# LSTM and spectral feed-forward on eight cores: the opening reordered, the bias spread into more banks, and the first weights loaded in larger transfers

### Which function is being tuned?

```python
def _lstm(input_seq, w, u, bias):
    x_proj = einsum('sbi,ih->sbh', input_seq, w) + bias
    def step(carry, xp_t):
        h_prev, c_prev = carry
        g = xp_t + h_prev @ u                 # 4 gates of 512 columns: I, F, O, C
        gates = sigmoid(g[:, :3 * H]); c_cand = tanh(g[:, 3 * H:])
        ...
        c = fg * c_prev + ig * c_cand
        h = og * tanh(c)
        return (h, c), h

def _ffn(x, w_freq_real, w_freq_imag, bias):
    x_freq = fft(x, axis=-1)
    return real(ifft(einsum('bnd,do->bno', x_freq, complex(w_freq_real, w_freq_imag)))) + bias

x = x + layernorm(_lstm(layernorm(x), w, u, bias))
x = x + layernorm(_ffn(layernorm(x), w_freq_real, w_freq_imag, ffn_bias))
```

### Which lines change?

x(0) is turned ahead of the bias spreads. The low part of the bias is subtracted on GpSimd, behind x(0)'s power, instead of on VectorE ahead of x(0)'s normalization. The bias of C, I and O is spread twice, into step 0's bank and into step 1's, so step 1 needs no seed for them; `bias_all` is copied from the second bank. C's and I's weights come in transfers of two row blocks (512 KB), x(1) ahead of the first, and are still split one block at a time. C's products run step 0 first and then step 1, the spreads of O and F between the first of them. Blank products: 9 and 1 to begin with instead of 7 and 1, and the two later ones go.

```diff
-        SPREAD_BANK = {C: F, I: Y_BANK, O: X2_BANK, F: O}
+        SPREAD_BANKS = {C: (F, C), I: (Y_BANK, I), O: (X2_BANK, O), F: (H_BANK,)}
...
+    def transfers(load):
+
+        return [slice(0, 2), slice(2, 4)]
...
-        WARM_PRODUCTS = 7
+        WARM_PRODUCTS = 9
...
             load_x(0)
-            load_piece(("w", C), 0)
             load_x(1)
-            for n in range(1, KC):
-                load_piece(("w", C), n)
+            load(("w", C))
             load(("w", I))
...
             def first_c_parts():
-                pe.wait_ge(bias_ready, SPREAD_ORDER.index(C) + 1)
                 pe.wait_ge(first_half_hi_ready, 1)
                 pe.wait_ge(x_hi_ready, 1)
-                c_products(0, 0)
+                first_c_products(0, "high", [0])
+                first_c_products(0, "low w", [0])
+                spread_bias(O)
+                pe.wait_ge(x_lo_ready, 1)
+                first_c_products(0, "low x", [0])
+                spread_bias(F)
                 turn_x(1)
-                c_products(0, 1)
-                c_products(0, 2)
-                pe.wait_ge(seeded[C], 1)
+                first_c_products(0, "high", [1])
+                first_c_products(0, "low x", [1])
+                first_c_products(0, "low w", [1])
+                for k in (2, 3):
+                    first_c_products(0, "high", [k])
+                    first_c_products(0, "low x", [k])
+                first_c_products(0, "low w", [2, 3], last=True).then_inc(x_done, 1)
+                pe.wait_ge(bias_ready, SPREAD_ORDER.index(C) + 1)
                 pe.wait_ge(x_hi_ready, 2)
...
+                first_c_products(1, "high", range(KC))
+                first_c_products(1, "low w", range(KC))
                 pe.wait_ge(x_lo_ready, 2)
...
+                first_c_products(1, "low x", range(KC), last=True).then_inc(x_done, 1)
...
             def spread_bias(g):
-                bank, row = psum[:, SPREAD_BANK[g], :], pick[:, COLUMN_OF_GATE[g], :]
-                pe.matmul(bank, row, bias_split[:], start=True, stop=True).then_inc(bias_spread, 1)
+                for bank in SPREAD_BANKS[g]:
+                    pe.matmul(psum[:, bank, :], pick[:, COLUMN_OF_GATE[g], :], bias_split[:], start=True, stop=True
+                              ).then_inc(bias_spread, 1)
...
             fill(WARM_PRODUCTS, H_BANK)
+            pe.wait_ge(ident_ready, 1)
+            turn_first_x()
             pe.wait_ge(pick_ready, 1)
             pe.wait_ge(bias_hi_ready, 2)
             pe.wait_ge(bias_lo_ready, 1)
             spread_bias(C)
             spread_bias(I)
-            fill(1, H_BANK)
-            pe.wait_ge(ident_ready, 1)
-            turn_first_x()
-            spread_bias(O)
-            blank_products(I).then_inc(banks_opened, 1)
-            spread_bias(F)
             first_c_parts()
...
# ScalarE
-            keep_bias(C)
             weight_hi(("w", C), 0)
             first_x_hi()
             weight_hi(("w", C), 1)
-            seed(1, C)
             weight_hi(("w", C), 2)
+            weight_hi(("w", C), 3)
             x_hi(1)
+            keep_bias(C)
             keep_bias(I)
-            weight_hi(("w", C), 3)
-            seed(1, I)
...
             gate(0, C)
-            seed(1, O)
...
# VectorE
             x_stats(0)
-            dve.wait_ge(bias_hi_ready, 1)
-            dve.tensor_sub(bias_split[LO_ROWS], bias_row[LO_ROWS], bias_split.bitcast(F32)[LO_ROWS]
-                           ).then_inc(bias_lo_ready, 1)
             x_norm(0)
             x_stats(1)
+            weight_lo(("w", C), 0)
             x_lo(0)
-            weight_lo(("w", C), 0)
             x_norm(1)
             weight_lo(("w", C), 1)
             weight_lo(("w", C), 2)
+            weight_lo(("w", C), 3)
             x_lo(1)
-            weight_lo(("w", C), 3)
...
# GpSimd
             rstd_x(0)
+            pool.wait_ge(x_rstd_ready, 1)
+            pool.wait_ge(bias_hi_ready, 1)
+            pool.tensor_tensor(bias_split[LO_ROWS], bias_row[LO_ROWS], bias_split.bitcast(F32)[LO_ROWS], ALU.subtract
+                               ).then_inc(bias_lo_ready, 1)
+            pool.wait_ge(bias_lo_ready, 1)
             rstd_x(1)
```

More of the change, by code:

```diff
@@ L86, in seed_count @@
         assert t > 0
-        if g in (C, I) and t > 1:
-            return 1 if t == 2 else t - 1
-        return t
+        if g == F:
+            return t
+        return t - 1 if g == O or t == 2 else t - 2
     W_GATES = [C, I, O, F]
@@ L129, in build @@
         HI_ROWS, LO_ROWS = slice(0, 4), slice(32, 36)
-        SPREAD_BANK = {C: F, I: Y_BANK, O: X2_BANK, F: O}
+        SPREAD_BANKS = {C: (F, C), I: (Y_BANK, I), O: (X2_BANK, O), F: (H_BANK,)}
+        SPREADS = sum(len(banks) for banks in SPREAD_BANKS.values())
         M_BANKS = (X_BANK, X2_BANK, Y_BANK, H_BANK)
@@ L257, in build @@
         x_loaded = [sem(f"x_loaded{t}") for t in range(T)]
-        first_loaded = [sem(f"first_loaded{k}") for k in range(KC)]
+        first_loaded = [sem(f"first_loaded{k}") for k in range(len(transfers(WEIGHTS[0])))]
         weight_loaded = {(load, n): sem(f"loaded_{load[0]}{load[1]}_{n}") for load in WEIGHTS[1:]
-                         for n in range(len(pieces(load)))}
+                         for n in range(len(transfers(load)))}
         spectrum_loaded = [sem(f"spectrum_loaded{r}") for r in range(2)]
@@ L317, in build @@
         x_done = sem("x_done")
-        banks_opened = sem("banks_opened")
         seeded = {bank: sem(f"seeded{bank}") for bank in (C, I, F, O, X2_BANK, Y_BANK)}
@@ L387, in wait_loaded @@
         def wait_loaded(eng, load, piece):
[L389 to L392, removed]
+            rows = pieces(load)[piece]
+            n = next(n for n, ks in enumerate(transfers(load)) if ks.start <= rows.start < ks.stop)
+            eng.wait_ge(first_loaded[n] if load == WEIGHTS[0] else weight_loaded[load, n], 16)
         def by_quarter(row):
@@ L423, in load_piece @@
             def load_piece(load, n):
-                ks, place = pieces(load)[n], raw_of[load[0]][load[1]]
-                pair = (w if load[0] == "w" else u)[COLUMN_OF_GATE[load[1]], ks.start // 2]
-                source = pair.rearrange("p (k n) -> p k n", k=2)[:, ks.start % 2:ks.start % 2 + ks.stop - ks.start, :]
+                ks, place = transfers(load)[n], raw_of[load[0]][load[1]]
+                source = (w if load[0] == "w" else u)[COLUMN_OF_GATE[load[1]], n].rearrange("p (k n) -> p k n", k=2)
                 loaded = first_loaded[n] if load == WEIGHTS[0] else weight_loaded[load, n]
@@ L431, in load @@
             def load(load):
-                for n in range(len(pieces(load))):
+                for n in range(len(transfers(load))):
                     load_piece(load, n)
             def load_spectrum(r):
-                sp.wait_ge(bias_spread, len(SPREAD_ORDER))
+                sp.wait_ge(bias_spread, SPREADS)
                 sp.dma_start(stage[r][:], spectrum[r]).then_inc(spectrum_loaded[r], 16)
@@ L539, in wait_opened @@
             def wait_opened(t, g):
-                if t == 0:
+                if t == 1 and g != F:
                     pe.wait_ge(bias_ready, SPREAD_ORDER.index(g) + 1)
-                else:
+                elif t > 0:
                     pe.wait_ge(seeded[bank_of(t, g)], seed_count(t, g))
@@ L607, in x_part, with first_c_products @@
                 mm.then_inc(x_done, 1)
-            def c_products(t, k, last=False):
+            def first_c_products(t, kind, ks, last=False):
                 bank = psum[:, bank_of(t, C), :]
[L612 to L618, removed]
+                left = left_lo[t] if kind == "low x" else left_hi[t]
+                right = w_lo[C] if kind == "low w" else w_hi[C]
+                for k in ks:
+                    if kind == "low w":
+                        wait_split(("w", C), k)
+                    else:
+                        wait_split_hi(("w", C), k)
+                    mm = add_to(bank, left[:, k, :], right[:, k, :], last=last and k == ks[-1])
+                return mm
@@ L620, in first_c_parts @@
             def first_c_parts():
-                pe.wait_ge(bias_ready, SPREAD_ORDER.index(C) + 1)
                 pe.wait_ge(first_half_hi_ready, 1)
                 pe.wait_ge(x_hi_ready, 1)
-                c_products(0, 0)
-                turn_x(1)
-                c_products(0, 1)
-                c_products(0, 2)
-                pe.wait_ge(seeded[C], 1)
-                pe.wait_ge(x_hi_ready, 2)
-                bank = psum[:, bank_of(1, C), :]
-                for k in range(KC // 2):
-                    add_to(bank, left_hi[1][:, k, :], w_hi[C][:, k, :])
@@ L634, in first_c_parts @@
-                for k in range(KC // 2):
-                    add_to(bank, left_hi[1][:, k, :], w_lo[C][:, k, :])
-                pe.wait_ge(x_lo_ready, 2)
[L637 to L641, removed]
+                first_c_products(0, "high", [0])
+                first_c_products(0, "low w", [0])
@@ L732, in spread_bias @@
```

(13 more changed lines are left out.)

### Where does the old version spend its time?

The page is one execution under the profiler, slowest core; times in us unless marked ns, Lnnn a source line. Parts: engine busy times, 40 slices in busy tenths (PEclk is TensorE's granted clock), DMA queues, the critical chain, the costliest instruction groups (busy, mean ns, idle before and its releaser), DMA issues.

```text
span 210.3 us, 2756 instructions; the slowest of 8 cores (208.6 to 210.3 us)
## 1 busy us (share of the span) xinstructions
PE 201.9 (96%) x918; PEld 167.0 (79%) x918; DVE 151.9 (72%) x338; ACT 93.3 (44%) x155; POOL 33.9 (16%) x56
## 2 busy tenths in 40 slices
PE   7799999999999999999999999999999999999990
PEld 4578888888889888888888888888888888888880
DVE  3587489979993997998943999179970588135984
ACT  3786698525766203547006451064313551136060
POOL 4201000501001140000400044001610023001274
PEclk9999999999999999999999999999999999999997
DMA  5999999800220023530342132513334011310015
GB/s 132 243 371 326 321 330 358 296 14 3 75 75 0 3 84 99 166 100 2 103 137 62 50 117 87 139 60 98 105 112 140 0 51 50 104 49 0 0 40 210
DMA packets 18320, 24.78 MB, mean 118 GB/s; under 512 B 2041, under 2 KB 11001, under 8 KB 18050
## 3 DMA queue, kind: packets, MB, share of 16 engines
q1 hardware_dynamic: 18002, 24.20, 35.9%
q10 hardware_dynamic: 304, 0.41, 0.6%
HBM read 18.04 MB, written 6.55 MB: 117 GB/s over the span
## 4 chain that ended last, share of the span: by engine, by line
PE 92%; POOL 2%; DMA 2%; ACT 1%; DVE 1%; issue 1%; POOLq 0%; ACTq 0%; DVEq 0%
PE psum L537 85%; POOL y_late L1482 2%; DMA bias_row<-gate_bias 2%; PE psum L506 1%; PE psum L671 1%; PE psum L668 1%; PE psum L669 1%; PE psum L735 1%; PE psum L697 0%; PE psum L695 0%; PE psum L696 0%; PE psum L514 0%; DVE w_lo_c L1132 0%; DVE bias_split L1332 0%; ACT y_late L944 0%
## 5 line engine op out<-in xcount | busy, mean ns | idle before, releaser
L1123 DVE TENSOR_TENSOR left_lo<-xn,left_hi 128x512 fp32r<-128x512 f32 x5 | 3.5, 691 | 21.2 <-ACT left_hi L852 21.2
L1463 POOL TENSOR_TENSOR h_rstd<-h_ve,minus_half 128x1 f32<-128x1 f32 x8 | 5.3, 664 | 81.9 <-DVE h_ve L1081 81.9
L1463 POOL TENSOR_TENSOR x_rstd<-x_ve,minus_half 128x1 f32<-128x1 f32 x16 | 12.1, 756 | 36.0 <-DVE x_ve L1081 36.0
L877 ACT ACTIVATE gate_c<-psum 128x512 f32<-128x512 f32 x8 | 4.8, 602 | 29.3 <-PE psum L537 29.2
L889 ACT COPY psum<-bias_all 128x512 f32<-128x512 f32 x28 | 16.6, 593 | 0.7
L537 PE MATMUL psum<-u_hi,left_lo 128*128 128x512 f32 x56 | 15.3, 389 | 0.0
L537 PE MATMUL psum<-u_hi,left_hi 128*128 128x512 f32 x56 | 15.3, 389 | 0.0
L537 PE MATMUL psum<-u_lo,left_hi 128*128 128x512 f32 x56 | 15.0, 389 | 0.0
L877 ACT ACTIVATE gate_io<-psum 128x512 f32<-128x512 f32 x16 | 9.5, 594 | 12.0 <-PE psum L537 12.0
L537 PE MATMUL psum<-w_hi,left_hi 128*128 128x512 f32 x52 | 14.6, 393 | 0.0
L537 PE MATMUL psum<-w_hi,left_lo 128*128 128x512 f32 x52 | 14.4, 389 | 0.0
(11 more groups left out here) (198 smaller groups left out, 510.6 us busy)
## 6 DMA issues: line engine op xcount, KB each, us to landing
w_lo_raw<-w SPq DMA_DIRECT2D x4, 512.0 KB, 10.2
u_lo_raw<-u SPq DMA_DIRECT2D x4, 512.0 KB, 16.3
stage<-spectrum SPq DMA_DIRECT2D x2, 1024.0 KB, 19.8
blocks_x<-xn SPq DMA_DIRECT2D x7, 256.0 KB, 2.0
x<-blocks_x SPq DMA_DIRECT2D x28, 64.0 KB, 2.0
blocks_x<-gate_f SPq DMA_DIRECT2D x5, 256.0 KB, 2.0
xn<-blocks_x SPq DMA_DIRECT2D x20, 64.0 KB, 2.1
blocks_h<-gate_io SPq DMA_DIRECT2D x5, 256.0 KB, 2.0
```

The costliest lines, as they stand in the source:

```text
L877: act.activation({C: gate_c, I: gate_io, F: gate_f, O: gate_io}[g][:], psum[:, bank_of(t, g), :], ACT.Tanh if g == C else ACT.Sigmoid).the ...
L1123: dve.tensor_sub(*lo_views(input_lo[t], input_hi[t], "x", t)).then_inc(x_lo_ready, 1)
L1463: pool.tensor_tensor(r[:, t, :], ve[:, t, :], minus_half[:], ALU.pow).then_inc(ready, 1)
```

### How long did it take before?

| what | value |
|---|---|
| time, median of 3 runs | 212.34 us (211.88 to 212.93) |
| the profiled execution: its time | 212.45 us |
| its span, slowest core; all cores | 210.3 us; 208.6 to 210.3 us |
| granted TensorE clock, dies 0 and 1 | 0.994, 0.996 |
| busy: TensorE products, VectorE, ScalarE, GpSimd | 201.9 (96%), 151.9 (72%), 93.3 (44%), 33.9 us (16%) |
| chain that ended last, by engine | TensorE 92%, GpSimd 2%, DMA 2% |

### What was predicted before the run?

TensorE was taken to bound the kernel, so only the dense run's start counted: 9.3 + 1.9 = 11.2 us against 12.09, less some 0.2 for added spreads. Gain 0.7 of 212.34 us: 211.6, range 210.8 to 212.6.

### Did it help?

Change in run time: +0.4%.

The changed kernel takes 212.90 us (median of 22 runs, 212.49 to 214.84) against 212.34 us before; the ratio is 1.004, with a 95% interval of 1.0024 to 1.0056. The change makes the kernel slower by 0.4%, some 0.85 us, where 0.7 us faster had been forecast; the two medians lie 0.56 us apart, inside that interval. Slow executions, in which a whole die ran at a lower granted clock or the time was over 1.5% above the kernel's fastest, are left out of every median, mean and ratio here. The profiled execution took 213.2 us with spans of 210.1 to 211.2 us.

What follows compares the result with a forecast made beforehand.

Steps and rivals of the forecast that it cites:

- TensorE's dense run: From the end of x(1)'s turn at 12.09 us: 57 products without a wait in 12.96 us; only its start changes.
- the 0.69 us subtraction: On VectorE at 5.80 us, ahead of x(0)'s normalization: taking the bias subtraction away lets x(0) be turned earlier.
- x(0)'s high part: Before the dense run: pair lands near 7.9, a cast of 0.62 and two halves of x of 0.38 give 9.3 us.
- The landing itself: First weights, now a pair behind x(1): estimated to land near 7.9 us, when the second single block did.
- 0.69 us fewer: Between x(0) high and the dense run: w's low part goes where VectorE waits anyway, 2.57 - 0.69 = 1.88 us.
- The three added spreads: Ahead of the turn, perhaps at TensorE's slow early pace: they take back some 0.2 us.
- The strongest way to be wrong that was named: Pair lands only at 9.4 us, x(0)'s high part queued behind it on ScalarE: dense run at 12.7, 213.0 us.

### Why was the prediction wrong?

The main cause: the change put two delays on two parallel paths into the start of TensorE's dense run. C's first weights came as a pair, so that their cast began at 7.9 to 8.8 us in place of 6.6 to 7.9, and GpSimd's subtraction made x(0)'s normalization 1.59 us long in place of 0.55. With both put back, the kernel took 0.999 of the time before (0.9957 to 1.0023). With single blocks alone put back into the changed kernel, or the subtraction alone, it took 1.0041 (1.0003 to 1.0079) and 1.006 (1.0027 to 1.0093), so neither alone is shown to better the 1.004. In the kernel before, the subtraction on GpSimd alone cost 0.52% (0.3 to 0.73), and the pairs alone 1.28% (0.85 to 1.72), part of it because the granted clock fell to 0.50 on the three slowest cores. The rest of the change, with x(1) first, is worth a gain: with single blocks and the subtraction on VectorE behind the normalization it took 0.9974 (0.9957 to 0.9991).

- **That TensorE's dense run, from the turn of x(1) on, fixes the end: right.** The mean start of that turn moved from 10.35 to 11.32 us over the eight cores, and the mean span from 209.4 to 210.6, so 1.0 of 1.2 us. The time went up by 0.4%, some 0.85 us.
- **That the 0.69 us subtraction leaves x(0)'s path: wrong, and with the wrong sign.** The forecast put its new place at no cost. It left VectorE, but runs on GpSimd at the same time as the normalization, which then takes 1.59 us instead of 0.55. That is 1.04 more for 0.69 less: the normalization ended at 7.12 us on the mean of eight cores, against 6.53 before. With the subtraction on VectorE behind the normalization, x(0) was turned at 5.9 to 6.5 us in place of 6.9 to 7.7.
- **That x(0)'s high part would be ready near 9.3, against 9.52 before: the estimate was nearly right, the comparison wrong.** After the change it is ready at 9.0 to 10.0, mean 9.4. But 9.52 before was read from the slowest core alone, the latest of the eight; on the others it was ready at 7.8 to 9.0, and the mean was 8.4. ScalarE casts the first weights ahead of x(0) in both kernels, but only the pair made it wait: with single blocks put back into the changed kernel the mean was 8.4 again, so the pair cost 1.0 us on average, and the slowest core's start (12.1) was no measure for the others. The landing itself was estimated at 7.9 and was 8.25 on average, by when its cast began.
- **That 0.69 us fewer would lie between x(0)'s high part and the turn of x(1): half right.** On seven cores it took VectorE 1.91 us before; after the change, TensorE's list in that stretch (two products, two spreads, a product, a spread) became the bound, with 1.55 to 1.57 on the four cores at full pace and 1.95 to 2.55 on the four that began at half pace, where it took back all of the gain. The three added spreads were priced at 0.2 us; at the measured 0.23 us each they are 0.7, and at half pace, 0.43 each, 1.3.
- **The strongest way to be wrong that was named (the pair lands at 9.4, 213.0 us) was the right place at the wrong size:** the pair's lateness was named, but 8.25 us was enough, beside the slow normalization, which was not named.

The Trainium skill's page "GPSIMD Engine Reference", section "Specifications", says that GpSimd's interfaces to SBUF are shared with VectorE, with contention for VectorE's instructions in a two-port mode or with two inputs in SBUF. No run here shows whether the normalization is of these kinds, but the traces show it held up: it took 1.58 or 1.59 us beside GpSimd and 0.54 or 0.55 without it, in every kernel here.

Open: how the loss of the changed kernel divides between the two paths, since the later of them counts on each core. Over all executions the mean span of the eight cores was 210.2 us with the change, 209.7 with single blocks put back, 210.05 with the subtraction put back, and 209.2 with both; the slowest core's was 211.1, 211.2, 211.2 and 210.1. So single blocks alone relieve most cores, and the slowest only with the subtraction put back too. TensorE's clock has a part in it: in the one execution profiled, it rose to its upper level only after 10 us on four cores with the change, where it did so after 9 us on two before, and no run shows why. Not tried were the changed kernel without the doubled spreads and with the blank products as before.

### What carries over to other kernels?

Where several engines meet at the first product, size the first transfer for the first product alone: the same weights in blocks of 256 KB instead of 512 KB had the first one there some 1.6 us earlier on average, and the kernel took 0.9974 of the time before instead of 1.006. Before an operation is moved from VectorE to GpSimd, look at what VectorE does in that moment: 0.68 us taken off it cost 1.04 us in the instruction beside it. And read the opening on all cores before pricing a change to it: the slowest core of one execution may be late for its own reason, and a change that leaves it as it is can still make the others as late. Look, too, at the pace that TensorE has there on each core: in six of the eight executions profiled here, the slowest core was one where it was late to rise, or fell again.

### What did the runs show of the hardware that had not been expected?

GpSimd's subtraction of 4 x 512 elements, 1.26 us long, held a VectorE instruction of 128 x 512 elements up by 1.04 us, although it works on only four partitions. On all 24 cores of the three kernels that have it, the normalization ended 0.28 or 0.29 us behind the subtraction, though it had begun just ahead of it (5.20 and 5.24 us on core 5).

The early products run at one of two paces, and which one differs from core to core in the same execution. In the changed kernel, TensorE from 8 to 10 us (stretch, us, busy and instructions, granted clock, DMA share, GB/s), core 5 first and then core 2:

```profile
8.00:10.00 2.00, 2.00 (x6) 1.00 0.94 272
```

```profile
8.00:10.00 2.00, 1.71 (x9) 1.00 0.98 285
```

The two views print a granted clock of 1.00 alike, but on core 5 the trace holds no record of the clock before 10.7 us: its first one, at the upper level of 2.4 GHz, begins there, and on core 2 at 6.3. In all 64 core traces of the eight kernels, products of 512 columns started at least 0.426 us apart ahead of the first record, and as little as 0.224 to 0.227 us apart behind it. So the half pace is the lower level, and the pace doubles when the clock rises: by 7.7 us on 49 of these cores, and only at 9.4 to 13.2 on 15. In six of the eight profiled executions the slowest core was one of those 15 or one whose clock fell again, and in the other two there was no such core.

Both cores had run the same ten blank products from 1.45 to 6.1 us; core 5 then stood idle for 0.84 us ahead of x(0)'s turn and core 2 for 1.59, and it was core 2 that ran at full pace. In the three kernels with the slow normalization the clock rose late on 11 of 24 cores, in the three with the subtraction on VectorE behind the normalization on one of 24. No run here shows what decides it. The Trainium skill's page "TensorE: Matmul & The Clock Gate", part 1, gives start-to-start times of 426.7 and 215.7 ns for 512 columns at 1.2 and 2.4 GHz, near the two paces measured.
